# A post-norm decoder layer: three banks in rotation for scores and logits, and a lead-up to the experts in an order of its own

**Profiler page.** The page is one execution under the profiler, slowest core; times in us unless marked ns, Lnnn a source line. Parts: engine busy times, 40 slices in busy tenths (PEclk is TensorE's granted clock), DMA queues, the critical chain, the costliest instruction groups (busy, mean ns, idle before and its releaser), DMA issues.

```text
span 739.9 us, 15220 instructions
## 1 busy us (share of the span) xinstructions
PE 671.4 (91%) x5442; PEld 487.7 (66%) x5442; DVE 545.6 (74%) x1249; ACT 395.5 (53%) x748; POOL 520.9 (70%) x616
## 2 busy tenths in 40 slices
PE   3583899999999999999999999999999999999982
PEld 1161567767677777777676767777777767667651
DVE  5438579696978787786869787877868596867662
ACT  2141454657473747556564737475565647374642
POOL 7106457788787878787887878787878878765552
PEclk9997699999999999999999999999999999999995
DMA  5863442625334344435253444444352523302000
GB/s 149 225 175 135 138 151 87 202 85 182 101 117 165 124 158 123 159 103 200 86 196 92 131 145 124 159 135 146 111 194 88 202 79 95 115 18 115 14 6 24
DMA packets 57706, 93.49 MB, mean 126 GB/s; under 512 B 5400, under 2 KB 45208, under 8 KB 55576
## 3 DMA queue, kind: packets, MB, share of 16 engines
q1 hardware_dynamic: 57632, 92.53, 38.6%
HBM read 74.95 MB, written 17.04 MB: 124 GB/s over the span
## 4 chain that ended last, share of the span: by engine, by line
PE 60%; DVE 21%; issue 6%; POOL 5%; ACT 4%; DMA 3%; SPq 1%; DVEq 0%; ACTq 0%; POOLq 0%
PE ps_at L925 7%; PE ps_hid L852 6%; PE ps_moe L863 6%; PE ps_moe L866 6%; PE ps_hid L854 5%; PE ps_hid L853 5%; PE ps_moe L864 5%; DVE hid L772 4%; PE ps_score L908 4%; DVE smax L705 3%; PE ps_score L888 3%; DVE hid_l L752 3%; DVE o_tok L722 3%; POOL hid_l L460 2%; PE ps_pf L974 2%
## 5 line engine op out<-in xcount | busy, mean ns | idle before, releaser
L580 ACT ACTIVATE hid_h<-hid 128x512 fp32r<-128x512 f32 x256 | 159.6, 629 | 226.4 <-DVE hid L772 223.0
L460 POOL TENSOR_TENSOR hid_l<-hid,hid_h 128x512 fp32r<-128x512 f32 x128 | 164.5, 1285 | 125.8 <-ACT hid_h L580 115.1
L772 DVE SCALAR_TENSOR_TENSOR hid<-ps_hid,gates 128x512 f32<-128x512 f32 x256 | 176.0, 687 | 67.5 <-POOL hid_l L460 42.3
L852 PE MATMUL ps_hid<-x1h,win_h 128*128 128x512 f32 x256 | 110.8, 433 | 3.0 <-DVE hid L772 2.1
L863 PE MATMUL ps_moe<-hid_h,wout_h 128*128 128x512 f32 x256 | 112.7, 440 | 0.0
L866 PE MATMUL ps_moe<-hid_l,wout_h 128*128 128x512 f32 x256 | 103.5, 404 | 3.0 <-POOL hid_l L460 1.7
L854 PE MATMUL ps_hid<-x1l,win_h 128*128 128x512 f32 x256 | 101.4, 396 | 0.0
L853 PE MATMUL ps_hid<-x1h,win_l 128*128 128x512 f32 x256 | 101.2, 395 | 0.0
L864 PE MATMUL ps_moe<-hid_h,wout_l 128*128 128x512 f32 x256 | 100.4, 392 | 0.0
L752 DVE TENSOR_TENSOR hid_l<-hid,hid_h 128x512 fp32r<-128x512 f32 x128 | 93.2, 728 | 3.4 <-PE ps_moe L866 2.0
L705 DVE TENSOR_REDUCE smax<-ps_score 128x8 f32<-128x512 f32 x128 | 84.2, 680 | 12.1 <-PE ps_score L888 11.5
(11 more groups left out here) (95 smaller groups left out, 1034.1 us busy)
## 6 DMA issues: line engine op xcount, KB each, us to landing
gates<-gate_dram SPq DMA_DIRECT2D x16, 2048.0 KB, 7.6
k_stack<-k_dram SPq DMA_DIRECT2D x16, 384.0 KB, 3.6
k_heads<-k_dram SPq DMA_DIRECT2D x64, 96.0 KB
q_stack<-q_dram SPq DMA_DIRECT2D x16, 384.0 KB, 3.4
q_heads<-q_dram SPq DMA_DIRECT2D x64, 96.0 KB
xt<-in_x_t SPq DMA_DIRECT2D x16, 256.0 KB, 3.5
k_dram<-k_parts SPq DMA_DIRECT2D x16, 256.0 KB, 2.0
q_dram<-q_parts SPq DMA_DIRECT2D x16, 256.0 KB, 2.0
```

The source lines that it names most:

```text
L460: nc.gpsimd.tensor_tensor(hid_l[:, c % HB, :], hid[:, c % HB, :], hid_h[:, c % HP, :].bitcast(F32), ALU.subtract).then_inc(low_odd, 1)
L580: nc.scalar.activation(hid_h[:, c % HP, :], hid[:, c % HB, :], ACT.Copy).then_inc(high_done, 1)
L772: nc.vector.scalar_tensor_tensor(out=hid[:, c % HB, :], in0=ps_hid[c % 2][:], scalar=0.0, in1=gates[:, s.eu, c // 2, :], op0=ALU.max, op1= ...
L852: nc.tensor.matmul(ps_hid[c % 2][:], win_h[:, w], x1h[:, s.eu, :], start=True, stop=False)
```

**Timings so far.**

| | before |
|---|---|
| time, median of 3 runs | 741.63 us (740.94 to 741.91) |
| the profiled execution's own time | 741.79 us |
| its span in the profile | 739.9 us |
| PE busy | 671.4 us, 91% |
| DVE busy | 545.6 us, 74% |
| POOL busy | 520.9 us, 70% |
| ACT busy | 395.5 us, 53% |
| chain that ended last | PE 60%, DVE 21%, issue 6%, POOL 5%, ACT 4%, DMA 3% |

**Computes.**

```python
def reference(x, ctx_512, itok, Wq, bq, Wk, bk, Wv, bv, Wo, bo, proj_in, proj_out, ffn_W, ffn_b, ffn_logits, ffn_u):
    # attention: 16 heads of 8 values, 64 tokens
    scores = einsum('bqhd,bkhd->bhqk', q, k) / sqrt(8) + alibi_bias
    out = einsum('bhqk,bkhd->bqhd', softmax(scores), v)
    x = layernorm(x + out @ Wo.T + bo)
    # experts: 8 of them, 256 hidden values, gates by one-hot sums over 64 pairs
    h = relu(einsum('edi,bsi->bsed', proj_in, x))
    gate = einsum('bks,bkse->bse', ctx_512, one_hot(itok, 8))
    x = layernorm(x + einsum('bsei,bse->bsi', einsum('eid,bsed->bsei', proj_out, h), gate))
    # feed-forward: one of 8 operations, chosen at run time
    idx = argmax(log_softmax(ffn_logits) - log(-log(ffn_u)))
    return layernorm(x + x @ ffn_W[idx] + ffn_b[idx])
```

**Modification.** The banks `ps_score0`, `ps_score1` and `ps_gate` become `ps_soft0` to `ps_soft2`, which the eight score tiles and eight logit tiles of each block take in turn. The two other users of `ps_gate` move: the turned gates go to `ps_pf` and the turned expert sum to `ps_at`. The softmax sums are normalised as three tiles and one in place of two and two. Nearly all slot tables change. Steps -3 to -1 are no longer run from the tables: each engine has a function `ramp` with their work in its own order. There, the keys and queries of blocks 0 to 2 go through the banks that the experts use later, the raw output weights are loaded into buffers of their own, and the selected feed-forward weights are made by two products and two sums over all eight operations, the sums in step 0. Each DMA issue of the setup has a new place.

```diff
-PICK_AT = (0, 1, 2, 4, 6)
-PICKV_AT = (3, 3, 3)
+PICK_AT = (1, 1, 2, 5, 7)
+PICKV_AT = (2, 2, 3)
 PICKP, PICKV = 5, 3
-TREE_AT = (8, 10, 13, 13, 13)
-GATE_SLOT = 15
-
-SCORE_AT = (6, 6, 7, 8, 10, 10, 11, 12)
-MAX_AT = (6, 6, 8, 9, 10, 10, 12, 14)
-
-LOGIT_AT = (2, 2, 3, 3, 4, 4, 5, 5)
+TREE_AT = (7, 9, 9, 12, 13)
+GATE_SLOT = 14
+
+SCORE_AT = (5, 6, 7, 7, 9, 9, 9, 11)
+MAX_AT = (6, 7, 8, 8, 10, 10, 11, 13)
+
+LOGIT_AT = (2, 2, 2, 3, 3, 3, 5, 5)
 EXP_AT = (2, 2, 3, 3, 4, 4, 5, 6)
-WEIGH_AT = (3, 4, 6, 6)
-NORM_AT = (4, 6)
+WEIGH_AT = (3, 3, 5, 7)
+NORM_AT = (6, 8)
 SETUP_P = 4
-SETUP_B = 5
-SETUP_END = 30
+SETUP_BIAS, SETUP_MAX, SETUP_IN, SETUP_OUT, SETUP_END = 1, 3, 12, 14, 18
 
 K_SLOT, Q_SLOT, V_SLOT = 8, 10, 1
-KL_SLOT, QL_SLOT = 9, 11
-
-X2_SLOT, X2T_SLOT, FFN_SLOT, SUM_SLOT, STAT_SLOT, Y_SLOT = 4, 5, 7, 7, 8, 15
-
-RSTD1_SLOT, X2B_SLOT, RSTD2_SLOT, RSTD0_SLOT = 2, 7, 9, 10
-VAR1_SLOT, X1_SLOT = 2, 11
-
-
-EO_FIRST = (3, 5, 11, 13)
-HIGH_LAST = (1, 9)
+KL_SLOT, QL_SLOT = 9, 12
+
+X2_SLOT, X2T_SLOT, FFN_SLOT, SUM_SLOT, STAT_SLOT, Y_SLOT = 4, 5, 6, 7, 7, 15
+
+RSTD1_SLOT, X2B_SLOT, RSTD2_SLOT, RSTD0_SLOT = 2, 4, 9, 11
+VAR1_SLOT, X1_SLOT = 3, 11
+
+
+EO_FIRST = (2, 6, 12, 13)
+HIGH_LAST = (3, 10)
 LOW_LAST = (5,)
-POOL_FIRST = (1, 11, 13)
+POOL_FIRST = (2, 14)
 
 OT_SLOT, WO_SLOT = 8, 9
 X1T_SLOT, X1L_SLOT = 13, 15
 SUM0_SLOT, VAR0_SLOT, VAR2_SLOT = 9, 10, 9
 KEEP_SLOT = 4
-XB_SLOT = 0
-MH_SLOT, ML_SLOT = 0, 2
+MOET_SLOT, SUM1_SLOT = 1, 2
+XB_SLOT = 2
+MH_SLOT, ML_SLOT = 0, 3
 
 
 def due_at(table, c):
 
     return [n for n, slot in enumerate(table) if slot == c]
+
+
+REGIONS = 3
+
+
+def logit_unit(b, j):
+
+    return 16 * b + j
+
+
+def score_unit(b, j):
+
+    return 16 * b - 8 + j
...
-        ps_score = [bank("ps_score0"), bank("ps_score1")]
+        ps_soft = [bank("ps_soft0"), bank("ps_soft1"), bank("ps_soft2")]
         ps_pf = bank("ps_pf")
         ps_at = bank("ps_at")
-        ps_gate = bank("ps_gate")
...
+            def ramp():
+
+                write_k(0, 0)
+                write_q(0, 0)
+                sp.wait_ge(s_zero, 1)
+                sp.wait_ge(k_out, 32)
+                heads_k(0, 0)
+                read_q(0, 0)
+                for n in range(2):
+                    load_w(n, w_in)
+                read_k(0, 0)
+                sp.wait_ge(s_zero, 2)
+                heads_q(0, 0)
+                load_gate(1, 1)
+                for n in range(2, 4):
+                    load_w(n, w_out)
+                sp.dma_start(xtok[:, 0, :, :], x_tok[0]).then_inc(ld_xtok[0], 16)
+                send_max(0)
+                write_k(1, 1)
+                write_q(1, 1)
+                load_xt(2, 0)
+                read_k(1, 1)
+                read_q(1, 1)
+                heads_k(1, 1)
+                spread_gates(at(-1))
+                sp.dma_start(xtok[:, 1, :, :], x_tok[1]).then_inc(ld_xtok[1], 16)
+                load_gate(2, 0)
+                heads_q(1, 1)
+                sp.dma_start(ff_all[:, :, 0:D], ffn_w).then_inc(s_ffw, 16)
+                sp.dma_start(ff_all[:, :, D:2 * D], ffn_b.broadcast_to([P, NOPS, D])).then_inc(s_ffw, 16)
+                stack_k(2, 0)
+                stack_q(2, 0)
...
+            def ramp():
+                s, before = at(-1), at(-2)
+                high(ps_pf, kh, bks, pe_k, k_out, 0, kh_done)
+                high(ps_moe, qh, bqs, pe_q, q_out, 0, qh_done)
+                keep_vals(before)
+                high(ps_hid[0], kh, bks, pe_k, k_out, 1, kh_done)
+                high(ps_hid[1], qh, bqs, pe_q, q_out, 1, qh_done)
+                setup_logs()
+                nc.scalar.activation(gate_rows[:, 0:NT], minus_half[0:E, :], ACT.Exp)
+                high_max(0)
+                high_parts(win_h, 0)
+                high_parts(win_h, 1)
+                high_parts(wout_h, 2)
+                exps(s, 0)
+                exps(s, 1)
+                keep_rows(s, ps_moe)
+                exps(s, 2)
+                exps(s, 3)
+                high_parts(wout_h, 3)
+                for j in range(4, 8):
+                    exps(s, j)
+                out_turned(0)
+                keep_vals(s)
+                high(ps_hid[0], kh, bks, pe_k, k_out, 2, kh_done)
+                scale_out(0, 0, x1[:, 0, :, :])
+                x1_high(0, 0)
+                high(ps_hid[1], qh, bqs, pe_q, q_out, 2, qh_done)
...
-            nc.vector.memset(k_heads[0:ROWS, :, :, :], 0.0)
-            nc.vector.memset(q_heads[0:ROWS, :, :, :], 0.0).then_inc(s_zero, 1)
+            nc.vector.memset(pick[:], 0.0)
+            nc.vector.memset(k_heads[0:ROWS, :, :, :], 0.0).then_inc(s_zero, 1)
...
-            def setup_ffn():
+            def choose_ffn():
+
                 dve.wait_ge(s_ffw, 32)
-                for n in range(NOPS):
-                    for dst, src in ((ffw, ffw_all), (ffb, ffb_all)):
-                        if n == 0:
-                            did(nc.vector.tensor_scalar(dst[:], src[:, 0, :], choice[:, 10, 0:1], None, ALU.mult))
-                        else:
-                            did(nc.vector.scalar_tensor_tensor(out=dst[:], in0=src[:, n, :], scalar=choice[:, 10, n:n + 1],
-                                                               in1=dst[:], op0=ALU.mult, op1=ALU.add))
+                for n in range(2):
+                    part = ff_all[:, 4 * n:4 * n + 4, :]
+                    did(nc.vector.tensor_tensor(part, part, choice[:, 10, 4 * n:4 * n + 4].unsqueeze(2).broadcast_to([P, 4, 2 * D]), ALU.mult))
+
+            def sum_ffn(n):
+                did(nc.vector.tensor_reduce(ffwb[:, n, :], ff_all[:, :, D * n:D * (n + 1)].rearrange("p o x -> p x o"),
+                                            AX.X, ALU.add))
...
             def normalise(s, n):
 
-                dve.wait_ge(pe_pv, NT * s.ab + 2 * n + 2)
-                acc = ps_at[:, 0:H * VH].rearrange("p (j m b x) -> p j m b x", j=2, b=2, x=HD + 1)
-                nc.vector.reciprocal(rden[:], acc[:, :, :, :, HD]).then_inc(rden_done, 1)
+                first, tiles = REGIONS * n, (REGIONS, NT - REGIONS)[n]
+                dve.wait_ge(pe_pv, NT * s.ab + first + tiles)
+                acc = ps_at[:, 0:tiles * H // 2 * VH].rearrange("p (j m b x) -> p j m b x", j=tiles, b=2, x=HD + 1)
+                nc.vector.reciprocal(rden[:, 0:tiles], acc[:, :, :, :, HD]).then_inc(rden_done, 1)
                 if n == 0:
                     if due(s.ab):
                         dve.wait_ge(pe_ot, s.ab)
@@ -718,9 +799,9 @@
                 for h2 in range(2):
                     for b in range(2):
                         r = slice(L * h2, L * h2 + L)
-                        dst = o_tok[L * b:L * b + L, 2 * n:2 * n + 2, 64 * h2:64 * h2 + 64].rearrange("p j (m x) -> p j m x", x=HD)
+                        dst = o_tok[L * b:L * b + L, first:first + tiles, 64 * h2:64 * h2 + 64].rearrange("p j (m x) -> p j m x", x=HD)
                         last = nc.vector.tensor_tensor(dst, acc[r, :, :, b, 0:HD],
-                                                       rden[r, :, :, b].unsqueeze(3).broadcast_to([L, 2, H // 2, HD]), ALU.mult)
+                                                       rden[r, 0:tiles, :, b].unsqueeze(3).broadcast_to([L, tiles, H // 2, HD]), ALU.mult)
                 last.then_inc(otok_done, 1)
...
+            def ramp():
+                s = at(-1)
+                low(ps_pf, kl, kh, bks, kh_done, 0, kl_done)
+                low(ps_moe, ql, qh, bqs, qh_done, 0, ql_done)
+                nc.vector.memset(q_heads[0:ROWS, :, :, :], 0.0).then_inc(s_zero, 1)
+                low(ps_hid[0], kl, kh, bks, kh_done, 1, kl_done)
+                low(ps_hid[1], ql, qh, bqs, qh_done, 1, ql_done)
+                for n in range(PICKV):
+                    pick_expert(at(-2), PICKP + n)
+                dve.wait_ge(s_rest, 16)
+                dve.wait_ge(s_setp, SETUP_P)
+                bias()
+                choose_first()
+                for j in range(8):
+                    maximum(0, j)
+                low_max(0)
+                choose_last()
+                for n in range(PICKV):
+                    pick_expert(at(-1), PICKP + n)
+                for n in range(2):
+                    low_parts(win_l, win_h, n)
+                for n in range(2, 4):
+                    low_parts(wout_l, wout_h, n)
+                normalise(s, 0)
+                normalise(s, 1)
+                for j in range(2):
+                    maximum(1, j)
+                x_sum(0, 0)
+                stats(0, 0)
+                dve.wait_ge(ln_stat[0], 1)
+                variance(0, 0)
+                for j in range(2, 6):
+                    maximum(1, j)
+                low(ps_hid[0], kl, kh, bks, kh_done, 2, kl_done)
+                choose_ffn()
+                x1_low(0, 0)
+                for j in range(6, 8):
+                    maximum(1, j)
+                low(ps_hid[1], ql, qh, bqs, qh_done, 2, ql_done)
...
+            def start(s):
+                if s.fixed == 0:
```

(177 more changed lines are left out.)

262 lines of the change are left out of this document (129 added, 133 removed).

**Effect.** The kernel now needs 5.1% less time.

| | before | after |
|---|---|---|
| time, median | 741.49 us (4 runs, 740.94 to 741.91) | 703.72 us (4 runs, 701.18 to 704.57) |
| ratio, 95% interval | | 0.9485 (0.9458 to 0.9513) |
| the profiled execution's own time, its span | 741.79, 739.9 us | 702.94, 701.1 us |
| PE, DVE, ACT, POOL busy | 671.4, 545.6, 395.5, 520.9 us | 648.0, 558.9, 400.7, 529.0 us |
| experts of block 0 start | 83.16 us | 62.22 us |

What follows compares the result with a forecast made beforehand. TensorE was taken to bound the kernel from the second block on, a chain through every engine the lead-up. 741.6 - 21 (lead-up) - 2.5 (clock) - 1 (steps) = 717 us, 8 times in 10 between 708 and 729.

Steps and rivals of the forecast that it cites:

- the experts' start: Lead-up, bound by a chain through every engine: experts should start near 60 us in place of 83.16, 21 us off the time.
- term of 2.5 us for the clock: TensorE with fewer gaps should lose 2 to 3 us less to its low clock; 2.5 us in the sum.
- The first scores: Lead-up: q written right behind k, with one memset ahead, brings them from 23.4 us to about 15, 8 us.
- the sixteen small selections: Lead-up, 57.12 to 74.87 us, with maxima and operation choice: nearly all moves behind or beside the residual sum; 5 of 17.8 us stay.
- this stage comes out at about 0 to 3 us less: From the second block on, bound by TensorE: fewer switches gain 6 us, shared banks cost 3 to 6; 1 us in the sum.
- 6 us from fewer groups: From the second block on: about two score groups fewer per block, some 0.4 us each block, 6 us over the kernel.
- loss of 3 to 6 us to shared banks: Gate transposes and transposed expert sum in shared banks chain TensorE tighter to ScalarE and VectorE, costing 3 to 6 us.
- The rival: Shared banks put a 3 us wait into each of 16 blocks, 48 us against 24 gained: 765 us; slower had chance 0.04.
- next to no wait to take away: From the second block on, TensorE is busy 39.81 of 40 us (140 to 180 us), so a third bank removes almost no wait.

**Why the prediction was right on the experts' start and wrong on the steps.**

The forecast was 717 us (708 to 729); the kernel took 703.7. The direction held, the size did not. The steps gave some 17 us more than forecast, and a term of 2.5 us for the clock did not show.

**The main cause of the measured 38 us is twofold and about equal.** With every slot table as before, and only the new lead-up, the three banks and the new homes of the gates and the expert sum, the kernel took 722.4 us: 18.9 us, which by the trace lie ahead of the steady steps, as the step stays at 40.62 us against 40.55. The slot tables and the three-and-one split of the softmax sums give the other 18.7 us, mostly in the steps (39.41 us each), and they need the third bank: the same tables on two banks took 794.4 us. The new tables with the old lead-up were not tried.

**The experts' start came out as forecast, in part because errors cancelled.** The prediction said that a chain through all engines sets the experts' start, 83.2 us, and that maxima, the choice of the feed-forward operation and its selections need not stand before the residual sum; it forecast a start near 60 us, 21 us less. Measured: the sum starts at 49.8 in place of 74.9 us and the experts at 62.2, 20.9 us less. Its parts:

| | forecast | measured |
|---|---|---|
| up to the transposes of block 0's maxima (37.5 to 24.1 us) | 14.4 less | 13.4 less |
| from there to the end of the normalised output | nothing | 2.1 more (19.6 to 21.8) |
| from there to the residual sum | 12.8 less | 13.8 less (17.75 to 3.97) |
| from the sum to the experts | 6 more | 4.1 more (8.3 to 12.4) |

The first scores alone were forecast 8 us earlier and came 6.5 us earlier (23.56 to 17.08).

**The term for the clock did not show.** The prediction added 2.5 us for a TensorE with less time at its low clock. In both kernels the expert matmuls begin at the low level, one every 0.43 us: from 83.2 to 88.7 us before, from 62.2 to 68.1 after. From the experts' start to the transposes of block 3's maxima, two steps, the kernels take 82.5 and 80.8 us; the two steps alone should give 2.3 us of difference at 1.14 each, and there are only 1.8, so nothing is left for the clock. The mean granted clock of the profiled executions fell, from 0.973 to 0.957.

**With the old tables the new lead-up keeps only part of its gain.** There the experts start at 61.3 us, 21.9 us earlier than before, but the two steps from there to the transposes of block 3's maxima take 85.3 us against 82.5, with waits of 2.5 us in the first of them against 1.2, and the time is 18.9 us less.

**One reason within it fell.** The prediction counted the sixteen small selections among what the change takes off the path. Put back at the place where the products stand now, they delay the experts by 4.4 us, but the time stays at 703.5 us, as the new form has two sums of 2 us each on VectorE in step 0, and TensorE waits 0.54 and 1.38 us behind them, which the old one does not have. By the traces the gain lies in where they stand, behind the residual sum, and not in their form. To put them ahead of it again was not tried.

**The step that failed is "this stage comes out at about 0 to 3 us less".** It was a sum of two sizes, 6 us from fewer groups and 3 to 6 us lost to shared banks, and both were off:

- The loss of 3 to 6 us to shared banks did not come. With the turned gates and the expert sum in banks that others use and a third bank in rotation, but all tables old, a step took 40.62 us against 40.55. One wait of the feared kind is there, 0.2 us for the turned gates, ten times between 100 and 600 us; a wait inside a pair of weighings, 0.16 us, is gone in exchange. What the bank and the new homes do apart was not tried.
- The tables gave 1.14 us a step, not 0.4, or 15.8 us from block 3 to 15. The kind of gain was right, less switching on TensorE, but its price and its count were too low. The prediction took 0.2 us for each of two groups fewer. With three groups cut in two, work and slots unchanged, a step took 0.62 us more and the kernel 5.3; as a wait of about 0.4 us behind the keys went at the same time, the cuts themselves cost 0.99 us, 0.33 each, in the expert matmuls around a group and inside it. Runs of other work between expert matmuls fall by two, from 14 to 12, and inside the runs logits and scores stand in eight groups in place of ten.
- By start-to-start times of one step (40.56 against 39.37 us), waits account for some 0.2 of the 1.19 us, and they changed hands rather than went. Before, 0.34 us ahead of the keys and 0.23 between two weighings (2.15 us the pair, 1.92 where nothing holds it); after, about 0.35 ahead of the turned output.
- The other 0.97 us lies where nothing is waited for, and by the price of the cut groups it is mainly switching: lengthened expert matmuls, the wait ahead of the keys left aside, fall from 23 to 18 with 0.45 us; logits and scores lose 0.28, as twelve matmuls in a row take 0.78 us and four alone 0.34; keys and queries lose 0.16, weighings 0.12.

**Which table brings the gain can't be said of any alone.** They work as a set. With the scores, maxima and logits of before the kernel took 748.4 us, with the weighings and the split of before 734.9, with all tables old but the new scores, maxima and logits 736.4, and with new attention tables beside the old order of expert pieces and norms 725.9: each mixture is slower than all old (722.4) or all new (703.7). Each has a new wait in every step, such as 1.4 us on the normalised output or 0.7 us on an exponential, since every engine takes its work in order, and a piece moved on one engine meets a neighbour that was not moved on another.

**The rival did not come.** The prediction feared a wait of 3 us in each block from the banks that get a second user. In the kernel after, the longest wait of TensorE between 100 and 600 us is 0.6 us. A wait of 3 us can be had, but in the other banks: with only two for scores and logits, the third score tile of slot 9 waits 3.01 us, once in each step, for a maximum that stands one slot later. The third bank is what avoids it. It was said to have "next to no wait to take away", and in the old order that was nearly true: with it and the old tables the step did not get shorter. Its use is that it allows another order.

**What to carry to other kernels.**

A buffer more is worth what order it permits, so it has to be priced together with the schedule that uses it: here no gain without and over 90 us with it. On a queue that is 99% busy, add up start-to-start times by kind of work, not busy times, and count every place where the kind changes: here each group more cost 0.33 us, and the busy share was 99% before and after. A net difference of a step can hide such a price, as here 0.62 us for three groups held 0.99 of cost and about 0.4 of a wait that went. And tables that depend on each other are undone all at once; a single one undone measures the mismatch, not its own worth.

**What the runs showed of the hardware.**

TensorE pays for going to and fro between kinds of matmul: 0.08 us ahead of a group of 64-column ones in 16 bits, and 0.11 us at the first 128-column expert matmul behind it, by start-to-start times with the clock at 1.00; 0.33 us for each extra group by the run that cut three, what it costs inside the group included. The Trainium skill, TensorEngine Tiling (Array Packing), Key Properties, says that a change of the tiling mode drains TensorE. The trace agrees with a cost at each such change, but behind the four 128-column transposes of `x1` the next expert matmul takes 0.32 us as well (405.96 to 406.28 us before), so the mode is not all of it.

At the start of the experts the matmuls follow each other every 0.43 us, with a granted clock of 0.50 (the 1.2 GHz level), and from 68 us on every 0.23 us, with 1.00 (2.4 GHz), in the kernel after, where TensorE had been idle for 4.6 us ahead of them. The Trainium skill, TensorE: Matmul & The Clock Gate, Back-to-back issue gap, gives N / 1.2 ns for the low clock, 427 ns at 512 columns, which is this; for the high one it gives N / 2.4 + 2.5 ns, 216 ns, and the trace has 230.

The granted clock on record is not always what the matmuls show. Between 40 and 57 us of the kernel before it is 1.00, yet 32 weighings take 1.84 us there (at 45.62), as long as in the kernel after at 33.59 us, where it is 0.50; in the steady steps they take 1.06. So the durations of like matmuls are the better witness.

A busy share of 99% can hide waits. A matmul's record is 0.39 us long while the queue moves on after 0.23, so the wait of before ahead of the keys held the queue 0.34 us longer than an expert matmul takes, where the record shows 0.18 us of idle time. (Ahead of the queries, where nothing is waited for, there is no such lengthening.)

Small operations of the same shape vary with where they stand: the first two of the sixteen selections took 0.67 and 2.36 us in the kernel before and 0.20 and 0.64 us in the run that put them back. In the kernel before, GpSimd ran two sums from 64.66 to 68.31 us, beside the slow 2.36 us (from 64.69) and the next, 1.36 us; once it was done, the same form took 0.35 us. No run tried the one without the other.
